# Issuing the DMA of the softmax maxima one slot later on ScalarE's queue

**Trace summary.** The page is one execution under the profiler, slowest core; times in us unless marked ns, Lnnn a source line. Parts: engine busy times, 40 slices in busy tenths (PEclk is TensorE's granted clock), DMA queues, the critical chain, the costliest instruction groups (busy, mean ns, idle before and its releaser), DMA issues.

```text
span 586.2 us, 16787 instructions; the slowest of 8 cores (581.0 to 586.2 us)
## 1 busy us (share of the span) xinstructions
PE 535.8 (91%) x5994; PEld 439.3 (75%) x5994; DVE 456.5 (78%) x1762; ACT 403.4 (69%) x808; POOL 357.1 (61%) x574
## 2 busy tenths in 40 slices
PE   7889998999999899898999889898999889999996
PEld 6777776777777667677767677676877777889896
DVE  6689888798888979799898887757677766665765
ACT  4248677787777878687787868877686689654530
POOL 3327688877767787777688858767573345331212
PEclk9999999999999999899999999999999899999999
DMA  5652575635245457766959584687859861043022
GB/s 150 166 130 67 140 142 141 177 112 147 82 108 141 119 138 179 165 181 165 210 153 194 149 208 117 167 212 194 165 132 182 218 201 56 9 137 108 4 68 73
DMA packets 140011, 82.17 MB, mean 140 GB/s; under 512 B 10088, under 2 KB 139672, under 8 KB 139928
## 3 DMA queue, kind: packets, MB, share of 16 engines
q1 hardware_dynamic: 137688, 79.91, 54.9%
q10 hardware_dynamic: 2240, 1.19, 0.9%
HBM read 27.69 MB, written 14.69 MB: 72 GB/s over the span
## 4 chain that ended last, share of the span: by engine, by line
PE 53%; DVE 15%; POOL 9%; ACT 8%; issue 6%; DMA 6%; SPq 3%; ACTq 0%; POOLq 0%; DVEq 0%
PE bank L1271 7%; PE bank L1254 7%; PE bank L1197 6%; PE bank L1142 6%; DVE junk L1600 6%; PE bank L1179 5%; PE bank L1096 4%; PE bank L1099 4%; PE bank L1116 4%; DVE bank L1612 3%; SPq L965 3%; PE bank L1122 3%; POOL parts L1794 2%; DMA q_stack<-max_rows 2%; ACT probs L1385 2%
## 5 line engine op out<-in xcount | busy, mean ns | idle before, releaser
L1385 ACT ACTIVATE probs<-bank 128x512 f32<-128x512 f32 x256 | 152.3, 599 | 57.3 <-DVE bank L1612 43.7
L1600 DVE CUSTOM_DVE_ANT_0 junk<-bank,mask 128x256 bf16<-128x256 f32 (+1 forms) x512 | 153.4, 351 | 16.3 <-PE bank L1142 15.3
L1826 POOL TENSOR_TENSOR rstd<-moments,minus_half 128x1 f32<-128x1 f32 x80 | 47.1, 589 | 93.4 <-DVE moments L1696 89.7
L1612 DVE TENSOR_TENSOR bank<-bank,mask0t 128x512 f32<-128x512 f32 x96 | 66.1, 696 | 12.2 <-PE bank L1179 11.7
L1197 PE MATMUL bank<-probs,vals 128*17 128x128 f32 x2048 | 68.8, 275 | 2.2 <-ACT probs L1385 2.1
L1790 POOL TENSOR_TENSOR yproj<-yproj,parts 128x512 f32<-128x512 f32 x46 | 53.4, 1162 | 22.0 <-ACT parts L1346 21.4
L1794 POOL TENSOR_TENSOR parts<-yproj,parts 128x512 bf16<-128x512 f32 x46 | 53.5, 1165 | 12.8 <-ACT parts L1446 10.5
L1197 PEld LDWEIGHTS bank<-probs,vals 128*17 128x17 f32 x2048 | 50.8, 97 | 9.2 <-issue 3.0
L1142 PE MATMUL bank<-k_stack,q_stack 96*128 96x128 bf16 (+1 forms) x512 | 47.9, 223 | 10.6 <-DVE max_parts L1600 5.6
L1591 DVE TENSOR_REDUCE max_parts<-bank 128x4 f32<-128x512 f32 x64 | 42.2, 685 | 13.6 <-PE bank L1142 13.1
L1179 PE MATMUL bank<-q_stack,k_stack 99*128 99x128 bf16 (+1 forms) x512 | 50.3, 222 | 1.6 <-DMA q_stack<-max_rows 1.6
(11 more groups left out here) (182 smaller groups left out, 1448.1 us busy)
## 6 DMA issues: line engine op xcount, KB each, us to landing
q_stack<-parts SPq DMA_DIRECT2D x134, 128.0 KB
k_stack<-parts SPq DMA_DIRECT2D x96, 128.0 KB
q_stack<-parts SPq DMA_DIRECT2D x96, 64.0 KB
rows_o<-resid SPq DMA_DIRECT2D x8, 512.0 KB, 3.9
cols_o<-y_t SPq DMA_DIRECT2D x16, 256.0 KB, 3.7
xin<-cols_o SPq DMA_DIRECT2D x16, 256.0 KB, 4.9
resid<-rows_o SPq DMA_DIRECT2D x8, 512.0 KB, 5.0
x_pad<-in_x SPq DMA_DIRECT2D x8, 256.0 KB, 3.4
```

The costliest lines, as they stand in the source:

```text
L1385: nc.scalar.activation(probs[:, i % RING, :], tbank[i % 2][:, :], ACT.Exp).then_inc(att_exp, 1)
L1600: ins = nc.vector.tensor_tensor_reduce(out=junk[:, i % 2, cols], in0=sbank[i % 2][:, cols], in1=mask, scale=1.0, scalar=LOWEST, op0=ALU.ad ...
L1612: nc.vector.tensor_tensor(bank, bank, mask.unsqueeze(1).to_broadcast([P, 4, P]), ALU.add).then_inc(att_masked, 1)
L1826: nc.gpsimd.tensor_tensor(r, var, c["minus_half"][:, :], ALU.pow).then_inc(rstd_done, 1)
```

**Timings so far.**

| what | us |
|---|---|
| median of 2 runs | 587.86 (586.72 to 588.99) |
| profiled execution, its own time | 588.01 |
| its span, slowest core (cores: 581.0 to 586.2) | 586.2 |
| TensorE matmul busy | 535.8 (91%) |
| VectorE busy | 456.5 (78%) |
| ScalarE busy | 403.4 (69%) |
| GpSimd busy | 357.1 (61%) |

**Reference program.**

```python
def _L0(q, k, mask, ...):            # 8 heads, grouped convolutions for q, k, v
    scores = jnp.einsum('bhdl,bhdm->bhlm', qh, kh) / jnp.sqrt(H)
    att = jax.nn.softmax(scores - 1e9 * mask, axis=-1)
    o = jnp.einsum('bhlm,bhdm->blhd', att, vh)
    ...                              # + residual, layer norm
def _mha(v, k, q, mask, ...):        # 16 heads, depth 16
    logits = jnp.einsum('bhqd,bhkd->bhqk', qh, kh) / jnp.sqrt(depth)
    attn = jax.nn.softmax(logits + mask * -1e9, axis=-1)
    return jnp.einsum('bhqk,bhkd->bhqd', attn, vh) ... @ wo + bo
x = _L0(x, ctx, ...)
out1 = _layernorm(x + _mha(x, x, x, ...))
out2 = _layernorm(out1 + _mha(ctx, ctx, out1, ...))
ffn = jax.nn.relu(out2 @ ffn_w1 + ffn_b1) @ ffn_w2 + ffn_b2
return _layernorm(out2 + ffn)
```

**Patch.** The copy into `max_rows` stays where it was, at the end of its slot. The wait for that copy and the issue of the DMA move into the next slot, directly behind its exp and ahead of the head copy, normalise and the other steps of that slot.

```diff
                 nc.scalar.activation(rows, bank[0:3 * p.H, 0:P].bitcast(BF16), ACT.Copy).then_inc(work_out, 1)
+
+            def max_rows_in(u, half):
+
+                p = u.phase
                 act.wait_ge(work_out, banks.count(u, "max", half))
-                act.dma_start(stack_of(u, 0)[p.SCORED:p.STACKED, p.places((0,)), 2 * half * P:2 * (half + 1) * P], rows
-                              ).then_inc(max_in[half], 16)
+                act.dma_start(stack_of(u, 0)[p.SCORED:p.STACKED, p.places((0,)), 2 * half * P:2 * (half + 1) * P],
+                              max_rows[0:3 * p.H, :]).then_inc(max_in[half], 16)
...
                     if t in range(ATTENDED):
                         exp_step(unit(t), slot)
+                    for u, what, half, _, _ in banks.by_slot.get(now - 1, ()):
+                        if what == "max":
+                            max_rows_in(u, half)
                     for u, j in due(now, lambda u: u.phase.pv_at):
                         heads_copy(u, j)
```

**Forecast.** It took TensorE's attend, in a short ring with ScalarE's exp and VectorE's mask, as the bound. Costs of 5, 6 and 3 us (14), less 3 gained and 3 absorbed by waits, gave 8 us: 595.5 us, between 587 and 603.

**Outcome.** Run time stayed within half a per cent, up by 0.47%.

The kernel with the change took 590.89 us (median of 25 runs), the kernel before 587.87 us (23 runs): a ratio of 1.0047, with a 95% interval from 1.0032 to 1.0061, or 3.0 us. The forecast was 7.6 us. Runs in which a whole die showed a lower granted clock are left out of the ratios.

A forecast was written before the change was run, and what follows sets the result against it.

The forecast's parts named there:

- The sign: Whole kernel: slower, by 8 us; chances 0.01 faster by over 2%, 0.82 within 2%, 0.17 slower by over 2%.
- transfers in the convolution units: Seven convolution units: rows reach the attend that needs them 0.5 to 1 us late, costing 5 us.
- Where the moved issue starts: ScalarE's queue: the issue at 65.76 moves to about 67.24, the end of the next exp, 1.5 us later.
- the unit on which the forecast worked it out: Convolution unit with issue at 65.76 and attend at 70.08: rows there at 70.6, 0.5 to 1 us late.
- How long the transfer needs: From issue to attend: 3.3 us suffice, from the issue at 54.17 that had landed for the attend at 57.46.
- The head copy: ScalarE, copy at 67.14: pushed behind the moved issue by about 0.7 us, with no cost in the sum.
- Self-attention first halves: First self-attention phase (mha1), three slots and no slack: 4 units at about 1.5 us cost 6 us.
- Self-attention second halves: Second halves of the mha1 units: 4 times 0.8 us, costing 3 us.
- Padded-mask phase: Units of the padded-mask phase: many slots of slack, so no cost.
- The gain of 3 us from exps freed of the issue: ScalarE: a 0.72 to 0.76 us issue leaves the exp's front; 3 us saved over 32 issues, in work behind the copy.

**Why the forecast had the right sign and more than twice the size.**

The main cause of the loss is what the moved issue does in two places, and both are small. In the second halves of the convolution units it stands ahead of the head copy on ScalarE's sequencer. The copy starts 0.82 us after its exp in place of 0.50 us, TensorE turns the heads that much later, and the attend of slot 7 (of the unit's 16) falls behind by about 0.33 us in each of five units, 1.6 us in all, of which one unit takes its 0.33 us back at once. With only these issues moved the kernel took 591.1 us beside 589.4 us (ratio 1.0028, interval 1.0008 to 1.0049), and with the issue put behind the head copy those steps were gone. In the first halves of the self-attention units the rows land after the attend that needs them: the wait for them there rose from 0.6 to 2.1 us per core, nearly all of it in the first and the last of the four units. TensorE's granted clock fell to the 1.2 GHz level at 8 of 16 places around these stalls (two stretches on eight cores) in place of 2. With only these moved the kernel took 590.4 us beside 589.4 us (1.0016, interval 0.9999 to 1.0033), with 10 such drops. With both taken out and every other issue still late, the mean span of the cores was 0.2 ± 0.4 us over the kernel before; with the whole change on the same chip it was 2.9 ± 0.9 us over it, and with the two places alone 1.9 ± 0.7 us. The 1.0 us between the last two is within the noise and not explained; waits for the rows in a self-attention second half, which only the whole change has, may carry part of it.

The sign came out right partly by luck. Of its 8 us (587.9 us and 8 us are 595.9 us, and the forecast wrote 595.5 us) the forecast charged 5 us to transfers in the convolution units that were never late, and nothing to the head copy, which is what did cost time there.

Point by point:

- **Where the moved issue starts: wrong, and the main miss.** The forecast put it at the end of the next exp, 1.5 us later than before. The trace shows it at the exp's start (both at 66.44 us), 1.3 us after the copy in place of 0.4 us: 0.9 us later. As the attend itself is 0.3 us later too, it comes 3.8 us after the issue in place of 4.3 us; that alone takes away the lateness in the unit on which the forecast worked it out, even with its own 3.3 us for the transfer. Here an issue runs beside the activation ahead of it, while the next activation waits until the issue is over: the head copy starts at 67.26, the issue ends at 67.15. By the Trainium skill, "Perfetto Trace Analysis", section "Sequencer Loop", the sequencer pushes an engine instruction into the queue for engine instructions, and starts to execute a control instruction in ucode. If the issue of a DMA is one of the latter, the two rows that start at 66.44 agree with that.
- **How long the transfer needs: 5 us charged, nothing measured.** The forecast took 3.3 us from issue to attend, from an attend that had not waited, and that was only an upper bound for that place. In the second halves of the convolution units 3.3 to 4.6 us were left after the change, and no attend of them waited for the rows on any core. The time needed isn't one figure. Attends that did wait came 2.8 us after the issue at the least (2.3 us with the issue two slots later), but about 4.2 us after it in the last self-attention unit. With the issue two slots later the slack does run out: 17 waits, 18.0 us on core 0, and 610.9 us.
- **The head copy: seen, and given no price.** The forecast said that it would be pushed back by 0.7 us and added nothing for it. It is later by 0.3 us, because the issue overlaps the exp, and this delays TensorE in five units: 1.6 us.
- **Self-attention first halves: right place, too large.** They were charged 6 us, 1.5 us in each of four units. The waits for the rows there rose by 1.5 us per core in all. Two of the four units hardly waited, with 2.9 and 3.4 us left from issue to attend. The unit that already waited 0.85 us waited 1.40 us, 0.55 us more and not 1.5 us, since its issue moved by 0.86 us relative to the copy. The clock drops near these stalls were not in the sum: the self-attention units of the change took 135.4 us on the one core that had no drop in them, 136.3 us on average on the five with one, and 137.0 us on the two with two.
- **Self-attention second halves: charged 3 us, too large.** In the traces of the six kernels that moved them the attend waited there for the rows, 0.1 to 1.0 us per core in all, and without the move less than 0.05 us. Four slots on, the schedule had taken nearly all of it back in three of the four units; in the third unit 0.0 to 1.2 us (mean of the cores) stayed, 0.4 us in the first execution of the whole change and 1.2 us in a second one.
- **Padded-mask phase: right, as far as the traces resolve it.** The attends there waited 0.2 us per core for the rows at the most, and the phase took 0.2 us more on average in the six kernels that moved its issues by one slot, with a scatter from 0.3 us less to 0.8 us more.
- **The gain of 3 us from exps freed of the issue: mostly wrong.** They wait for the mask (49.1 us after, 43.7 us before). One place shows a gain, slot 6 of the last convolution unit: 0.5 to 0.7 us in every kernel that moves the issues of the convolution units' second halves. With the issue behind the head copy, so that this doesn't hide the gain, the convolution units took 0.2 to 0.8 us less than before.

How the small steps add up to the slowest core's 3.0 us isn't told to the tenth: other moved issues and later waits take some of them back, and the clock drops go with longer spans. In the profiled execution of the change the convolution units took 0.2 us less than before, the self-attention units 1.9 us more, and the padded-mask units 0.2 us more (mean of the cores). In 24 runs of the change the cores at a mean granted clock of 0.999 or more took 584.6 us on average, and those under 0.9925 took 587.5 us.

**What to carry to other kernels.**

Before moving a DMA issue on a compute engine's queue, look at what stands behind it at the new place: in the trace of the change a 0.71 us issue ran beside the exp ahead of it, but the activation behind it started only when the issue was over. Price the transfer by attends or other consumers that did wait for it, as an interval in which nothing waited is only an upper bound; and take them from the stage in question (2.8 us in one unit here, 4.2 us in another). And a transfer with a few tenths of slack is best left where it is: one slot later cost 0.5%, two slots cost 4%.

**What the runs showed of the hardware beyond what was expected.**

- A DMA issue of 0.71 us on ScalarE's queue ran beside a 0.60 us exp from the exp's start. Placed behind the head copy in program order it started 0.4 us ahead of that copy's start (65.92 and 66.32), and the head copy was not held up (0.49 us after its exp).
- A stall of 0.9 us at an attend was followed by a granted clock of about 0.5; another of 1.4 us was not (1.00 in the 3 us behind it). Kernels one slot late in the self-attention first halves had 8 to 10 such drops at 16 places, and kernels with them in place 2 to 4. The Trainium skill, "TensorE: Matmul & The Clock Gate", section "What's actually happening", says that the clock gate is set by how busy the array has been recently. These counts agree.
